# A ScalarE reduction that reads PSUM instead of the copied tile, in the edge loop of a graph network

## Chip, cores and metric

One core of one Trainium2 chip runs the whole program. The metric is the device time in microseconds (us), the median of several executions. The engines are TensorE (PE; PEld is its weight load), VectorE (DVE), ScalarE (ACT), GpSimd (POOL) and SyncE (SP, which only issues transfers). Each works through its own instruction list in order and waits on semaphores for the others.

## What is computed

Two graph layers over 6250 nodes and 200000 edges, sorted by destination, width 256, all in float32. The part that matters here is the per-edge work of the second layer:

```python
npj  = relu(layer_norm(x @ Wp + bp, gp, betap))            # 6250 x 20
kron = einsum('ea,ek->eak', npj[src], npj[dst])            # 200000 x 400
kron = relu(layer_norm(kron @ Wk + bk, gk, betak))         # 200000 x 256
kron_feat = segment_sum(kron, dst)
logits = relu(concat(x[dst], x[src]) @ We + be)
a = softmax of logits over the edges of each dst
context = relu(segment_sum((x @ Wn + bn)[src] * a, dst))
```

Before it comes the first layer (weighted messages, scatter-add, a linear map, layer norm) and after it a GRU, two layer norms and a residual per node.

## The kernel before

The program runs in stages: sorting and maps, the messages of the first layer, the node tables, the **edge stage** (which the change touches), and the last stage per node.

In the edge stage the edges lie in 164 groups of SG = 16 tiles of 128 edges. A group is cut in ST = 4 quads of G = 4 tiles; a quad is written (g, u, s), group, ring slot and place s = 0 to 3 in its group, and tile i of a group is tile j of quad s, i = 4s + j. All engines loop over turns of UN = 4 groups, that is 16 quads, 41 turns in all (the first one unrolled). In one step each engine handles several quads at different depths: `here` is the quad whose gathered rows are taken up, `turned` the one before it and `main` the one before that; `one` and `two` are the groups one and two before the group of `main`.

For each tile:

- POOL gathers 128 rows of the node table from HBM by an indirect transfer (L872), 16 in a group, into a ring of 4 groups. SP loads the matrix that belongs to the tile's destinations.
- DVE forms `products` (L1566) for a quad, PE transposes them (`turn_products`, L1806), ACT copies the transposes out of PSUM (`evacuate`, L1028).
- PE multiplies by the loaded matrix (`linear`, L1977; each product is two recorded instructions) into one of three PSUM banks, `bank_of(i)`, taken in turn. Column 0 is the logit, columns 1 to 256 the Kronecker feature. The semaphore `e_h` counts these.
- The bank is copied to SBUF (`hgb`): tiles j = 0, 1, 2 of a quad by DVE (`copied`, L1577, counted in `e_hg`), tile j = 3 by ACT (`copied`, L1049, counted in `e_hga`). A bank may be overwritten by the product three tiles on once its copy is counted.
- ACT squares the 256 features of the copied tile and sums them (`square`, L1041; in the trace an ACTIVATE and an ACTIVATION_READ_ACCUMULATOR). This is the variance. `e_sq` counts the squares.
- For a whole group ACT takes the square root (`deviations`, L1054), DVE its reciprocal (`reciprocals`, L1647), and DVE scales and clips each tile (`clipped`, L1641). PE sums clipped tiles by destination (L1986) and weighted node rows (L1995).

The softmax runs beside this, spread over the steps: DVE's `logits`, `row_max`, `slot_max` (ending with `dif`, L1610), `weighted_onehots`, `slot_weights`; ACT's `slot_exponentials` (at s = 1) and `exponentials` (at s = 2); PE's small transposes, such as `turn_logits`, which waits for the slot exponentials.

The order within a step is written out by hand. PE: linear(main, 1), turn_products(turned), linear(main, 2), linear(main, 3), small products of the softmax, linear(turned, 0), sums of earlier groups. DVE: copied(main, 0), copied(main, 1), a softmax piece, products(here), copied(main, 2), a softmax piece, four clipped tiles of group `one`; at s = 2 of main a step starts with L1552 and L1556, and the loop turn closes just before one in four of these.

Of the kernel before, what the change touches and what calls it, by code (L numbers as in the profile page):

```python
# [25 lines left out]
D = 256  # L26
K = 20
G = 4
# [8 lines left out]
HC = D + 1  # L37
# [4 lines left out]
SG = 16  # L42
ST = SG // G
UN = 4
ROUND = 1.5 * (1 << 23)
TINY = 1e-20
BY_ACT = (3,)
BY_DVE = tuple(j for j in range(G) if j not in BY_ACT)
GD, GA = len(BY_DVE), len(BY_ACT)
LANES = G  # L50

ALU = mybir.AluOpType
ACT = mybir.ActivationFunctionType
# [47 lines left out]
def gnn_program(nc, io, V, E, EP):  # L101
# [30 lines left out]
    with ExitStack() as ctx:  # L132
        def sb(name, shape, dt=F32):
            return ctx.enter_context(nc.sbuf_tensor(name, shape, dt))

        def sem(name):
            return ctx.enter_context(nc.semaphore(name))
# [17 lines left out]
        ps = ctx.enter_context(nc.psum_tensor("ps", [P, 8, 512], F32))  # L155
# [6 lines left out]
        def cutter(arena):  # L162
# [97 lines left out]
        hgb = c(2, SG, MSG + 1)  # L260
# [51 lines left out]
        junk = sb("junk", [P, 2, HC])  # L312
# [46 lines left out]
        e_idx, e_oh, e_a, e_t, e_at, e_h, e_sq, e_sd, e_rs, e_hg, e_clip = (sem("e_" + n) for n in (  # L359
            "indices", "onehots", "products", "turned", "turned_sbuf", "linear", "squares", "deviation", "rstd",  # L360
            "copied", "clipped"))
        e_hga = sem("e_copied_by_scalar")
# [47 lines left out]
        def tiles_of(engine, tiles, g, n):  # L410

            _, v = nc.values_load_multi_w_load_instructions(
                tiles[0:1, bass.ds(g, n)], engines=[engine], min_val=0, max_val=NT - 1,
                skip_runtime_bounds_check_because="the map is clamped to the last tile")
            return v

        def first_rows(firsts, g, n):

            _, v = nc.values_load_multi_w_load_instructions(
                firsts[0:1, bass.ds(g, n)], engines=[ENG.SP], min_val=0, max_val=E,  # L420
                skip_runtime_bounds_check_because="the rows are clamped to the edges' number")
            return v
# [14 lines left out]
        def past(engine, sem, n):  # L437

            if not isinstance(n, int) or n > 0:
                engine.wait_ge(sem, n)  # L440
# [14 lines left out]
        def bank_of(i):  # L455
            return 2 if i == SG - 1 else 1 + i % 3

        def last_in_bank(i):

            return {0: 4, 1: 2, 2: 4, SG - 1: 2}.get(i, 3)  # L460

        def quad(it, k):

            if isinstance(it, int) and it * UN * ST + k < 0:
                return None
            return it * UN + k // ST, (k // ST) % UN, k % ST

        def earlier(it, main, n):

            g, u, _ = main  # L470
            return None if isinstance(it, int) and g < n else (g - n, (u - n) % UN)
# [427 lines left out]
        def _(act):  # L899
# [123 lines left out]
            def evacuate(q):  # L1023
                g, u, s = q
                n = g * ST + s
                act.wait_ge(e_t, n + 1)
                past(act, e_h, (n - 1) * G)
                nc.scalar.activation(prods_t[0:KM, s % 2, :], ps[0:KM, 0, :], ACT.Copy).then_inc(e_at, 1)  # L1028

            def square(q, j):  # L1030
                g, u, s = q
                i = s * G + j
                t = g * SG + i
                if j in BY_DVE:
                    act.wait_ge(e_hg, g * (ST * GD) + (s * GD + BY_DVE.index(j) + 1))
                else:
                    act.wait_ge(e_hga, g * (ST * GA) + (s * GA + BY_ACT.index(j) + 1))
                past(act, e_sq, t - 1)
                if i == 0:
                    past(act, e_sd, g - 1)  # L1040
                nc.scalar.activation(junk[:, i % 2, 0:D], hgb[:, u % 2, i, 1:HC], ACT.Square, scale=1.0 / 16,  # L1041
                                     accum_out=var[:, u % 2, i:i + 1]).then_inc(e_sq, 1)

            def copied(q, j):
                g, u, s = q
                i = s * G + j
                act.wait_ge(e_h, g * SG + (i + 1))
                past(act, e_pk, (g - 2) * SG + (i + 1))
                nc.scalar.activation(hgb[:, u % 2, i, 0:HC], ps[:, bank_of(i), 0:HC], ACT.Copy).then_inc(e_hga, 1)  # L1049

            def deviations(g, b):
                act.wait_ge(e_sq, (g + 1) * SG)
                past(act, e_rs, g - 1)
                nc.scalar.activation(std[:, b, :], var[:, b, :], ACT.Sqrt, bias=eps_c[:, :]).then_inc(e_sd, 1)  # L1054

            def exponentials(g, b):
                act.wait_ge(e_mr, g + 1)
                past(act, e_t2, g)
                nc.scalar.activation(e1, ps[:, 6, 0:P], ACT.Exp, scale=-1.0, bias=mrow[:, b:b + 1]).then_inc(e_e1, 1)

            def slot_exponentials(g, b):
                act.wait_ge(e_dif, g + 1)
                nc.scalar.activation(fac[0:QN, :], dif[0:QN, :], ACT.Exp)
                past(act, e_t4, g)
                nc.scalar.activation(ex_c[0:QN, :], ps[0:QN, 6, 0:P], ACT.Exp, scale=-1.0,  # L1065
                                     bias=mold[0:QN, b:b + 1]).then_inc(e_exc, 1)

            def context_rows(g):
                act.wait_ge(e_pc, (g + 1) * SG)
                past(act, e_k2, 2 * g)  # L1070
                nc.scalar.activation(ps_c, ps[:, 5, 0:MSG], ACT.Copy).then_inc(e_ps, 1)

            def kron_rows(g):
                act.wait_ge(e_pk, (g + 1) * SG)
                past(act, e_k2, 2 * g - 1)
                nc.scalar.activation(ps_k, ps[:, 4, 0:MSG], ACT.Copy).then_inc(e_ps, 1)

            def edge_functions(it):
                for k in range(UN * ST):
                    main, turned = quad(it, k - 2), quad(it, k - 1)  # L1080
                    if main is None:
                        if turned is not None:
                            evacuate(turned)
                        continue
                    g, u, s = main
                    one, two = earlier(it, main, 1), earlier(it, main, 2)
                    evacuate(turned)
                    square(main, 0)
                    if s == 0 and one is not None:
                        deviations(one[0], one[1] % 2)  # L1090
                    if s == 1 and two is not None:
                        kron_rows(two[0])
                    if s == 2 and two is not None:
                        context_rows(two[0])
                    square(main, 1)
                    if s == 1 and two is not None:
                        slot_exponentials(two[0], two[1] % 2)
                    copied(main, 3)
                    if s == 2 and one is not None:
                        exponentials(one[0], one[1] % 2)  # L1100
                    square(main, 2)
                    square(main, 3)

            edge_functions(0)
            with act.Fori(1, NS // UN) as it:
# [47 lines left out]
        def _(dve):  # L1153
# [417 lines left out]
            def copied(q, j):  # L1571
                g, u, s = q
                i = s * G + j
                dve.wait_ge(e_h, g * SG + (i + 1))
                if j == 0:
                    past(dve, e_pk, (g - 2) * SG + (i + G))
                nc.vector.tensor_copy(hgb[:, u % 2, i, 0:HC], ps[:, bank_of(i), 0:HC]).then_inc(e_hg, 1)  # L1577

            def all_copied(g):
                dve.wait_ge(e_hg, (g + 1) * (ST * GD))  # L1580
                dve.wait_ge(e_hga, (g + 1) * (ST * GA))

            def logits(g, u):
                all_copied(g)
# [217 lines left out]
        def _(pe):  # L1802
# [44 lines left out]
            for ic in range(2):  # L1847
                for oc in range(2):
                    i = 2 * ic + oc
# [14 lines left out]
            with pe.Fori(0, NGM // 4) as it:  # L1864
                nt = tiles_of(ENG.PE, block_tile, it * (4 * G), 4 * G)
                for u in range(4):
                    g, q = it * 4 + u, u % 2
# [97 lines left out]
            def linear(q, j):  # L1965
                g, u, s = q
                i = s * G + j
                t = g * SG + i
                if j == 0:
                    pe.wait_ge(e_at, g * ST + s + 1)  # L1970
                    pe.wait_ge(e_mld[s], 16 * G * (g + 1))
                quads, r = divmod(i - last_in_bank(i), G)
                if r in BY_DVE:
                    past(pe, e_hg, g * (ST * GD) + (quads * GD + BY_DVE.index(r) + 1))
                else:
                    past(pe, e_hga, g * (ST * GA) + (quads * GA + BY_ACT.index(r) + 1))
                mm(ps[:, bank_of(i), 0:HC], prods_t[0:KM, s % 2, j * P:(j + 1) * P], m_ring[0:KM, i, :],  # L1977
                   start=True, stop=True).then_inc(e_h, 1)

# [204 lines left out]
```

## Time and profile before

| what | value |
|---|---|
| median of 3 runs | 8344.35 us (8341.23 to 8357.87) |
| the profiled execution's own time | 8344.35 us |
| its span in the profile | 8342.8 us |
| busy over the span: PE, DVE, ACT, POOL | 72%, 65%, 45%, 65% |
| edge stage in the trace, about | 4250 to 7620 us |
| mean granted TensorE clock over the span | 0.807 of full speed |

The shares are averages over stages with different limits, so the edge stage has to be read by itself. The trace lists every instruction with its start and length, and for idle time of an engine what ended it; "issue" is a wait for nothing that the profile shows, such as the engine fetching its next instructions.

### The profile page before, as it was taken

What the parts mean: (1) busy time and instruction counts of PE and PEld (TensorE: products, weight loads), DVE (VectorE), ACT (ScalarE), POOL (GpSimd) and SP (SyncE); (2) the same over time, 40 slices, a digit from 0 to 9 for tenths busy, and PEclk for the clock granted to TensorE, in tenths of its full rate; (3) what the DMA queues carried; (4) which work ended last, traced back from release to release, by engine and by line L of the source; (5) the groups of instructions that cost most, each with busy time, mean ns of one, the idle gap of its engine ahead of it and who ended that gap; (6) DMA issues with size and microseconds to landing.
All of it is one profiled execution on the core that took longest, in us unless ns stands there. A gap on an engine that the chain in (4) does not pass through costs nothing. (4 is left out here: it accounts for less than half of the span.)

```text
span 8342.8 us, 165191 instructions
## 1 busy us (share of the span) xinstructions
PE 5976.0 (72%) x30417; PEld 3860.1 (46%) x30418; DVE 5439.6 (65%) x18468; ACT 3758.4 (45%) x10876; POOL 5388.9 (65%) x4486
## 2 busy tenths in 40 slices
PE   5056666666666666667767878887888788887998
PEld 4044444444444444433334545454555455454444
DVE  8454444444444444445558888888888888886777
ACT  4022222222222222223346767676767676675333
POOL 0078888888888888732247777777777777775000
PEclk9566666666666666666679999999999999999888
DMA  3267777777777777767778888888888888886100
GB/s 140 62 104 103 103 102 103 102 104 103 105 102 103 103 104 103 97 205 279 281 227 226 227 224 229 224 229 223 227 225 227 224 229 225 227 226 183 33 19 18
DMA packets 1305699, 1331.04 MB, mean 160 GB/s; under 512 B 395583, under 2 KB 1175205, under 8 KB 1290425
## 3 DMA queue, kind: packets, MB, share of 16 engines
q0 software_dynamic: 370640, 628.26, 40.3%
q1 hardware_dynamic: 929504, 671.42, 29.9%
q10 hardware_dynamic: 5124, 27.73, 0.8%
q14 instruction: 419, 3.43, 0.1%
q8 instruction: 12, 0.20, 0.0%
HBM read 885.57 MB, written 441.17 MB: 159 GB/s over the span
## 5 line engine op out<-in xcount | busy, mean ns | idle before, releaser
L872 POOL DMA_INDIRECT arena_n<-tab_dram,idxs x2624 | 2564.8, 977 | 854.2 <-issue 753.1
L816 POOL DMA_INDIRECT lane_dram<-arena_e,idxq x1616 | 2616.2, 1619 | 524.4 <-issue 439.9
L1977 PE MATMUL ps<-arena_n 126*128 126x257 f32 x5234 | 1635.8, 411 | 465.3 <-DVE arena_e L1577 444.3
L1876 PE MATMUL ps<-arena_n,arena_r 128*128 x3232 | 1369.3, 597 | 355.5 <-ACT arena_r L956 355.5
L1977 PEld LDWEIGHTS ps<-arena_n 126*128 126x128 f32 x5234 | 869.5, 194 | 903.9 <-DVE arena_e L1577 611.1
L1876 PEld LDWEIGHTS ps<-arena_n,arena_r 128*128 128x128 f32 x3232 | 934.6, 303 | 642.8 <-issue 453.4
L1041 ACT ACTIVATE junk<-arena_e 128x256 f32<-128x256 f32 x2616 | 1067.6, 412 | 273.8 <-DVE arena_e L1577 273.0
L1870 PE MATMUL ps<-oh 128*128 128x128 f32 x3232 | 654.1, 365 | 742.8 <-DVE oh L1385 711.4
L1641 DVE SCALAR_TENSOR_TENSOR arena_e<-arena_e,rstd,ps 128x256 f32<-128x256 f32 x2608 | 1075.3, 475 | 31.6 <-DVE rstd L1647 31.1
L960 ACT ACTIVATE arena_e<-ps 128x256 f32<-128x256 f32 x1616 | 621.3, 384 | 1017.7 <-PE ps L1876 1001.1
L1157 DVE TENSOR_SCALAR recq<-arena_n 128x16 f32 (+1 forms) x404 | 74.5, 184 | 1457.6 <-POOLq L821 1451.0
L1870 PEld LDWEIGHTS ps<-oh 128*128 128x128 f32 x3232 | 558.5, 260 | 982.2 <-DVE oh L1385 940.7
L1577 DVE COPY arena_e<-ps 128x257 f32<-128x257 f32 x1962 | 780.3, 419 | 61.2 <-PE ps L1977 60.2
L956 ACT ACTIVATE arena_r<-ps 128x512 f32<-128x512 f32 x404 | 241.2, 597 | 1238.0 <-PE ps L1870 1132.3
L1028 ACT ACTIVATE arena_n<-ps 126x512 f32<-126x512 f32 x655 | 391.2, 597 | 738.5 <-PE ps L1806 584.0
L1806 PE MATMUL ps<-ident,arena_n 128*126 128x128 f32 (+1 forms) x3109 | 545.0, 279 | 218.7 <-ACT arena_n L1065 195.1
L1806 PEld LDWEIGHTS ps<-ident,arena_n 128*126 128x126 f32 (+1 forms) x3109 | 407.7, 143 | 378.7 <-issue 301.2
L1566 DVE TENSOR_TENSOR arena_n<-arena_n,oh 128x504 f32<-128x504 f32 x656 | 445.7, 679 | 145.4 <-DMA arena_n<-tab_dram,idxs 101.9
L1041 ACT ACTIVATION_READ_ACCUMULATOR junk<-arena_e 128x1 f32 x2616 | 505.7, 193 | 0.0
L1389 DVE SCALAR_TENSOR_TENSOR junk<-arena_e,recq,arena_n 128x128 f32<-128x128 f32 x1616 | 470.3, 346 | 0.0
L1986 PE MATMUL ps<-arena_e,oh 128*32 128x257 f32 x5216 | 468.3, 403 | 0.0
L1385 DVE TENSOR_SCALAR oh<-arena_e,recq 128x128 f32<-128x128 f32 x1616 | 449.4, 379 | 0.0
(316 smaller groups left out, 7484.6 us busy)
## 6 DMA issues: line engine op xcount, KB each, us to landing
arena_n<-m_dram SPq DMA_DIRECT2D x2624, 126.5 KB
arena_e<-src_dram SPq DMA_DIRECT2D x1616, 64.0 KB
m_dram<-arena_e SPq DMA_DIRECT2D x49, 1413.5 KB, 4.8
m_dram<-arena_e SPq DMA_DIRECT2D x49, 1285.0 KB, 4.5
arena_n<-tab_dram,idxs POOLq DMA_INDIRECT x2624
hist_dram<-arena_r SPq DMA_DIRECT2D x163, 253.0 KB
arena_n<-rec_dram SPq DMA_DIRECT2D x1616, 2.0 KB
lane_dram<-arena_e,idxq POOLq DMA_INDIRECT x1616
```

The costliest lines, as they stand in the source:

```text
L816: nc.gpsimd.indirect_dma_start(out=lane_dram, in_=msgs[:, u, j, :], in_offset=None, out_offset=bass.IndirectOffsetOnAxis(ap=idxq[:, u, j:j ...
L872: nc.gpsimd.indirect_dma_start(out=feat[:, u, i, :], out_offset=None, in_=tab_dram, in_offset=bass.IndirectOffsetOnAxis(ap=idxs[:, u, i:i ...
L960: nc.scalar.activation(msgs[:, u, j, :], ps[:, 2 + j, 0:D], ACT.Copy).then_inc(m_msg, 1)
L1041: nc.scalar.activation(junk[:, i % 2, 0:D], hgb[:, u % 2, i, 1:HC], ACT.Square, scale=1.0 / 16, accum_out=var[:, u % 2, i:i + 1]).then_inc ...
L1389: ins = stt(out=junk[:, j // 2, (j % 2) * P:(j % 2 + 1) * P], in0=src_row[:, u, j * P:(j + 1) * P], scalar=r[:, j, 0:1], in1=earlier_of, o ...
L1577: nc.vector.tensor_copy(hgb[:, u % 2, i, 0:HC], ps[:, bank_of(i), 0:HC]).then_inc(e_hg, 1)
L1641: stt(out=h, in0=h, scalar=rstd[:, u % 2, i:i + 1], in1=floor, op0=ALU.mult, op1=ALU.max).then_inc(e_clip, 1)
L1806: return nc.tensor.transpose(out, src, ident[:, :])
L1870: ins = mm(ps[:, q, j * P:(j + 1) * P], oh[:, q, j * P:(j + 1) * P], oh[:, 2 + q, j * P:(j + 1) * P], start=True, stop=True)
L1876: mm(ps[:, 2 + j, 0:D], oh_t[:, q, j * P:(j + 1) * P], at(x_all, nt[u * G + j], D, MSG), start=True, stop=True).then_inc(m_x, 1)
L1977: mm(ps[:, bank_of(i), 0:HC], prods_t[0:KM, s % 2, j * P:(j + 1) * P], m_ring[0:KM, i, :], start=True, stop=True).then_inc(e_h, 1)
L1986: mm(ps[32 * j:32 * (j + 1), 4, 0:MSG], oh[:, u, 32 * i:32 * (i + 1)], hgb[:, u % 2, i, 1:1 + MSG], start=(s == 0), stop=(s == ST - 1)).th ...
```

## The change

ACT's square of a tile reads the PSUM bank directly, ahead of the copy, instead of the copied tile. It waits for the product (`e_h`) and no longer for the copy. Both copies now follow the square of their tile: DVE's `copied` waits for `e_sq` in place of `e_h`, ACT's own copy (tile j = 3) comes after its square in ACT's order. PE's wait for a free bank stays on the copies' counts. In ACT's order the square of tile 0 moves to the step before (`square(turned, 0)`, after linear(turned, 0)) and the copy of tile 3 goes to the end of the step.

```diff
-BY_ACT = (3,)
-BY_DVE = tuple(j for j in range(G) if j not in BY_ACT)
-GD, GA = len(BY_DVE), len(BY_ACT)
+GD = G - 1
...
             def square(q, j):
-                if j in BY_DVE:
-                    act.wait_ge(e_hg, g * (ST * GD) + (s * GD + BY_DVE.index(j) + 1))
-                else:
-                    act.wait_ge(e_hga, g * (ST * GA) + (s * GA + BY_ACT.index(j) + 1))
+                act.wait_ge(e_h, t + 1)
                 past(act, e_sq, t - 1)
...
-                nc.scalar.activation(junk[:, i % 2, 0:D], hgb[:, u % 2, i, 1:HC], ACT.Square, scale=1.0 / 16,
+                nc.scalar.activation(junk[:, i % 2, 0:D], ps[:, bank_of(i), 1:HC], ACT.Square, scale=1.0 / 16,
                                      accum_out=var[:, u % 2, i:i + 1]).then_inc(e_sq, 1)
-            def copied(q, j):
+            def copied(q):
                 g, u, s = q
-                i = s * G + j
-                act.wait_ge(e_h, g * SG + (i + 1))
+                i = s * G + GD
                 past(act, e_pk, (g - 2) * SG + (i + 1))
...
                         if turned is not None:
                             evacuate(turned)
+                            square(turned, 0)
                         continue
...
                     evacuate(turned)
-                    square(main, 0)
+                    square(main, 1)
                     if s == 0 and one is not None:
                         deviations(one[0], one[1] % 2)
                     if s == 1 and two is not None:
                         kron_rows(two[0])
                     if s == 2 and two is not None:
                         context_rows(two[0])
-                    square(main, 1)
+                    square(main, 2)
                     if s == 1 and two is not None:
                         slot_exponentials(two[0], two[1] % 2)
-                    copied(main, 3)
                     if s == 2 and one is not None:
                         exponentials(one[0], one[1] % 2)
-                    square(main, 2)
                     square(main, 3)
+                    square(turned, 0)
+                    copied(main)
...
             def copied(q, j):          # DVE
-                dve.wait_ge(e_h, g * SG + (i + 1))
+                dve.wait_ge(e_sq, g * SG + (i + 1))
```

The remaining edits rewrite the same counts of `e_hg` and `e_hga` without the two tuples; their values stay.

## Rows read from the trace of the kernel before

**Rows 1.** The page's first line.

```profile
span 8342.8 us, 165191 instructions
```

**Rows 2.** Stretches: length, busy time per engine, granted clock, share of DMA, GB/s.

```profile
4250.00:7620.00 3370.00, 2696.26 (x19521) 1683.66 (x19521) 2772.65 (x8133) 2336.79 (x7833) 2564.83 (x2624) 0.97 0.83 226
...
6066.00:6071.00 5.00, 4.04 (x17) 2.14 (x18) 4.68 (x15) 3.10 (x12) 3.78 (x5) 0.66 0.68 177
```

**Rows 3.** Instructions by line, 4600 to 7400 us: busy, mean ns, idle before.

```profile
L872 POOL DMA_INDIRECT arena_n<-tab_dram,idxs x2185 | 2135.4, 977 | 665.7 <-issue 626.1 <-PE ps L1995 23.8 <-DVE arena_n L1566 13.4
...
L1041 ACT ACTIVATE junk<-arena_e 128x256 f32<-128x256 f32 x2187 | 892.6, 412 | 215.4 <-DVE arena_e L1577 215.1
...
L1049 ACT ACTIVATE arena_e<-ps 128x257 f32<-128x257 f32 x547 | 205.4, 376 | 16.9 <-PE ps L1977 10.2
```

**Rows 4.** Waits, 4600 to 7400 us: total us, times, longest us.

```profile
DVE idxs L1552 <- issue: 91.9, 34, 3.6
DVE arena_n L1566 <- DMA arena_n<-tab_dram,idxs: 60.5, 56, 1.9
...
POOL arena_n L872 <- PE ps L1995: 23.8, 78, 0.3
```

**Rows 5.** Timeline (start, length), DVE's L1552, which comes once in a group.

```profile
4423.20 0.24 DVE L1552 COPY idxs<-arena_r 128x16 int32 x1 [3.09 <-issue]
...
6020.38 0.25 DVE L1552 COPY idxs<-arena_r 128x16 int32 x1
...
6039.71 0.25 DVE L1552 COPY idxs<-arena_r 128x16 int32 x1
...
7539.73 0.17 DVE L1552 COPY idxs<-arena_r 128x16 int32 x1 [1.97 <-issue]
```

**Rows 6.** Timeline, the step s = 2.

```profile
6020.52 0.60 PE L1806 MATMUL ps<-ident,arena_n 128*126 128x128 f32 x4
...
6020.63 0.75 DVE L1577 COPY arena_e<-ps 128x257 f32<-128x257 f32 x2
...
6021.24 0.60 ACT L1028 ACTIVATE arena_n<-ps 126x512 f32<-126x512 f32 x1 [0.44 <-PE ps L1806]
6021.74 0.41 ACT L1041 ACTIVATE junk<-arena_e 128x256 f32<-128x256 f32 x1
6022.05 0.19 ACT L1041 ACTIVATION_READ_ACCUMULATOR junk<-arena_e 128x1 f32 x1
```

**Rows 7.** Timeline, in the step s = 0.

```profile
6013.28 0.31 ACT L1054 ACTIVATE std<-var,eps_c 128x16 f32<-128x16 f32 x1
6013.49 0.40 ACT L1041 ACTIVATE junk<-arena_e 128x256 f32<-128x256 f32 x1
6013.62 0.25 DVE L1647 RECIPROCAL rstd<-std 128x16 f32<-128x16 f32 x1 [1.42 <-ACT std L1054]
...
6014.07 1.66 DVE L1641 SCALAR_TENSOR_TENSOR arena_e<-arena_e,rstd,ps 128x256 f32<-128x256 f32 x4 [0.20 <-DVE rstd L1647]
```

**Rows 8.** Timeline, around the start of a step s = 3.

```profile
6002.76 0.42 DVE L1577 COPY arena_e<-ps 128x257 f32<-128x257 f32 x1
...
6003.85 0.70 PE L1977 MATMUL ps<-arena_n 126*128 126x257 f32 x2
...
6005.10 0.60 ACT L1028 ACTIVATE arena_n<-ps 126x512 f32<-126x512 f32 x1 [0.19 <-PE ps L1806]
...
6005.43 0.75 DVE L1577 COPY arena_e<-ps 128x257 f32<-128x257 f32 x2
```

**Rows 9.** Timeline, at a turn of the loop (steps s = 2 and s = 3).

```profile
6066.39 0.60 ACT L1028 ACTIVATE arena_n<-ps 126x512 f32<-126x512 f32 x1 [3.35 <-issue]
6066.47 0.76 DVE L1577 COPY arena_e<-ps 128x257 f32<-128x257 f32 x2
...
6070.78 0.75 DVE L1577 COPY arena_e<-ps 128x257 f32<-128x257 f32 x2
...
6071.54 0.60 ACT L1028 ACTIVATE arena_n<-ps 126x512 f32<-126x512 f32 x1 [2.02 <-PE ps L1806]
```

More of the change, by code:

```diff
@@ L1580, in all_copied @@
                 dve.wait_ge(e_hg, (g + 1) * (ST * GD))
-                dve.wait_ge(e_hga, (g + 1) * (ST * GA))
+                dve.wait_ge(e_hga, (g + 1) * ST)
             def logits(g, u):
@@ L1972, in linear @@
                 quads, r = divmod(i - last_in_bank(i), G)
-                if r in BY_DVE:
-                    past(pe, e_hg, g * (ST * GD) + (quads * GD + BY_DVE.index(r) + 1))
+                if r < GD:
+                    past(pe, e_hg, g * (ST * GD) + (quads * GD + r + 1))
                 else:
-                    past(pe, e_hga, g * (ST * GA) + (quads * GA + BY_ACT.index(r) + 1))
+                    past(pe, e_hga, g * ST + (quads + 1))
                 mm(ps[:, bank_of(i), 0:HC], prods_t[0:KM, s % 2, j * P:(j + 1) * P], m_ring[0:KM, i, :],
```

## Prediction, made before the changed kernel ran

> **What bounds the kernel now.** I read the busy shares by stretch first, because the page's averages mix stages. The change touches only the edge stage, 4250 to 7620 us [rows 2]. In it DVE is busy 2772.65 of 3370 us (82%), POOL 2564.83 (76%), PE 80%, ACT 69%, and the granted clock is 0.97. No engine reaches 90%, so shares don't name the limit.
>
> Next the instructions by line. A gather on POOL takes 977 ns, and the 665.7 us of idle time before 2185 of them are nearly all "issue", about 0.30 us each [rows 3]. So POOL spends (2135.4 + 665.7) / 2185 = 1.28 us on each, back to back. Its waits for other engines are never longer than 0.3 us [rows 4], which is that same gap: POOL is never held up. 64 gathers of a loop turn (4 groups) cost 82.0 us.
>
> Then the pace. DVE's L1552 comes once a group. From the start of one turn at 4423.20 to that of another at 7539.73 are 38 turns: 3116.53 / 38 = 82.01 us per turn [rows 5], POOL's own figure. But two marks that follow each other inside a turn are only 19.33 us apart [rows 5], and so are 69 of the 163 such pairs (within 0.04 us): that is the pace of the loop of PE, ACT and DVE when nothing is missing. Once a turn DVE stops for "issue", 91.9 / 34 = 2.70 us [rows 4]. So the compute loop by itself needs 4 x 19.33 + 2.70 = 80.0 us, and the remaining 2.0 us per turn are waits for POOL's rows; some stand openly before `products` (60.5 us in 56 waits, [rows 4]). **The edge stage is bound by POOL, but the compute loop has only 0.50 us of slack per group.** Whatever the change adds beyond that is paid, 164 groups long, 41 turns.
>
> **The change, part by part.**
>
> *The square itself* moves from SBUF to PSUM. No row shows a square out of PSUM. Bounds: as now, 412 ns, or like ACT's copy of 257 columns out of PSUM, 376 ns [rows 3]. I keep 0.41 and note -0.04 as the other end. A square is complete 0.50 us after it starts (6021.74 to 6022.05 + 0.19, [rows 6]). The count `e_sq` may rise there, or already when the main part hands over, 0.31 us after the start; I take 0.50, as the sum is only then written, and keep 0.31. ACT has 31% idle time, so what it saves gains nothing by itself. Nothing is removed from POOL or DVE, PE keeps its products, no transfer is moved.
>
> *DVE's copies wait for ACT.* This is the added wait. Behind a copy that stands in DVE's queue stand the softmax piece, `products`, the next copy and four clipped tiles, and PE waits for these through its banks. I go through the four steps of a group with ACT's new order: evacuate, square 1, extras, square 2, extras, square 3, square 0 of the next quad, copy 3. Copy 0 is safe in all steps, since its square comes in the step before. Copy 1 now waits for evacuate and square 1.
>
> Step s = 2. DVE's two copies start at 6020.63, the second 0.33 us later (0.75 for both, the last one lasting 0.42), at 6020.96. ACT's evacuation starts only at 6021.24, because PE's transposes for it run until 6020.52 + 0.60 [rows 6]. These are late through a chain that the change doesn't shorten: `dif` on DVE at s = 1, then ACT's slot exponentials, then `turn_logits` on PE, which waits for them and stands ahead of this step's product 1 and transposes. So square 1 starts at 6021.24 + 0.50 = 6021.74 (there the next ACT instruction starts now), is counted at 6022.24 at the latest, and copy 1 starts near 6022.22 (I put 0.04 for the signal, as from 6013.28 + 0.31 to 6013.62 in [rows 7], and take 0.06 off because ACT reaches the slot exponentials a little earlier when it no longer waits for a copy at s = 1, an estimate). Stall: 6022.22 - 6020.96 = **1.26 us**. The old order hid this: there copy 1 needed only the product.
>
> Step s = 0. Copy 1 waits here too, but that is not what decides, because DVE stands 1.42 us for the deviation now [rows 7]. Square 2 stands behind `deviations` in ACT's order, so it starts at 6013.49 as the first square after the root does now, and is complete 0.50 later, at 6013.99. Copy 2, which is long done by then now, can start at 6014.03. Then come 0.33 for the copy and 0.45 from the reciprocal to the first clip (6013.62 to 6014.07, [rows 7]): the clips start at 6014.81 instead of 6014.07, **0.74 us** late. The old wait of 1.42 us doesn't vanish; it becomes a wait for the square.
>
> Step s = 3 costs nothing in an ordinary group. The copy at 6002.76 ends 1.26 later than now, at 6004.44; product 1 (now at 6003.85) follows it at 6004.48, the evacuation 1.25 after that as now, at 6005.73, and square 1 is counted at 6006.73. Copy 1, due at 6005.43 + 0.33 + 1.26 = 7.02 past 6000, is covered by 0.29 us [rows 8]. Step s = 1 is alike: product 1 there, too, runs as soon as copy 2 of s = 0 lets it, while DVE has four clips and three small logits instructions to do. If that thin cover is gone, each 0.1 us costs 0.1 us a group, 16 us in all. ACT's copy 3 ends 0.7 to 1.3 us later in a step, but PE needs it only for the second product of the next step (for the first one at a group's start), which in this walk comes later still; if not, PE would wait by the difference.
>
> So an ordinary group needs 19.33 + 1.26 + 0.74 = 21.33 us.
>
> The group at the loop's turn differs. ACT evacuates at 6066.39, DVE copies at 6066.47 [rows 9]: copy 1 stalls 6066.39 + 0.50 + 0.50 + 0.04 - 6066.80 = 0.63 us. Right after, the clock stands at 0.66 over 5 us [rows 2], so PE is slow and the next evacuation comes at 6071.54, 0.76 us after DVE's copies at 6070.78 [rows 9]. Moved by some 0.13 us (an estimate: the product of the next quad starts just after copy 1 now), its square is counted at 6072.71; copy 1, then due at 6071.74, stalls 0.97 us. With the 0.74: 2.34 us.
>
> **Sum.** A turn: 80.0 + 3 x 2.00 + 2.34 = 88.4 us, and POOL's 82.0 no longer binds. (88.36 - 82.01) x 41 = **+260 us**. On the profiled span of 8342.8 us [rows 1] that is 8603; its own time is 1.55 us above the span and equals the median shown, so 8604 us.
>
> Ends: with `e_sq` at 0.31 instead of 0.50 and squares 0.04 quicker, a group saves 0.5 us, so 86.4 and +178; without the second stall at the turn, 85.4 and +138: 8482. If the late evacuation seen at the turn shows in s = 3 of every group, 3 x 0.97 more per turn, +380: 8724.
>
> One rule bears on whether the wait could be let go. The Trainium skill, "PSUM — Partial Sum Buffer", section "PSUM bank collisions raise a hardware error", says that two engines must not touch one bank of a partition in the same cycle, two reads included. By it the square stands in full before the copy, and the sum is as above; if the two reads could overlap, with the copy gated by the product alone, nothing would be added. No row of this trace shows two engines reading one bank.
>
> **Rivals.**
>
> 1. *Not slower: the waits fit in the slack.* POOL's 82.0 us stays the bound as long as the compute loop grows by less than 0.50 us per group. For it: ACT idles 31%, and its squares no longer wait 215.1 us for copies [rows 3]. Against it: the evacuation that must precede square 1 at s = 2 alone starts after the copy does now [rows 6]. Time: 8344. Chance 0.09.
> 2. *Only one of the two stalls.* With that of s = 2 and the turn alone, 80.0 + 3 x 1.26 + 1.60 = 85.4, +139: 8483. With that of s = 0 alone, 83.0, +40: 8384. What speaks for it: in s = 0 DVE's work between copy 1 and the clips might settle otherwise. Chance 0.10.
> 3. *The clock falls.* New gaps on PE, above all at s = 0 while copy 1 waits, could bring the lower level that the turn shows in part (0.66 on the mean, between the levels of 1.2 and 2.4 GHz, [rows 2]) into other steps: 8724 and above. Against: PE is busy 80% at a mean of 0.97 now [rows 2], and the longer turn would only take this to 2696 / (3370 + 260) = 74%. Chance 0.08.
> 4. *Faster.* POOL is untouched, so a gain needs quicker gathers: their mean is 977 ns, and if DVE's pauses took 30 ns from each, 2624 x 0.03 = 79 us less, while the loop of 80.0 us would still have to fit. Chance 0.03.
>
> **How the numbers follow.** The forecast has 0.70. The range of 8480 to 8725 runs between the ends above; it leaves out rivals 1 and 4 and parts of 2 and 3, under 2 in 10. About 0.2% is what a measurement of this kernel tells from no change (17 us). Faster 0.03; within 0.2% 0.09; slower 0.88.
>
> **What would show it.** Right: marks of L1552 21.0 to 21.6 us apart inside a turn; DVE's L1577 waiting for ACT's square, some 1.2 us once a group at s = 2 and again at s = 0; POOL's gathers now waiting for PE or DVE by microseconds; no waits of `products` for gathers. Wrong: marks still 19.3 to 20 us apart with POOL unheld (rival 1), no wait at s = 0 or s = 2 (rival 2), a granted clock under 0.9 in the stage (rival 3). What would make the prediction wrong is an evacuation that comes earlier than I think, or a square counted earlier.

## Result: slower by 1.6%

The changed kernel takes 8485.7 us (median of 4 runs, 8474.03 to 8493.34), the kernel before, beside it, 8347.36 us (8341.23 to 8357.87): ratio 1.0164, 95% interval 1.0146 to 1.0181, or +138 us. The sign and the main mechanism, DVE's copies waiting for ACT's squares, came as forecast, and the time lies in the range, at its lower edge; the forecast of +260 us was nearly twice too much.

The first line of the page of the changed kernel, and its edge stage as one stretch (the columns as in [rows 2]):

```profile
span 8481.9 us, 164788 instructions
```

```profile
4250.00:7760.00 3510.00, 2740.83 (x19522) 1716.36 (x19522) 2788.50 (x8132) 2257.61 (x7837) 2553.57 (x2618) 0.97 0.80 216
```

The stage is some 140 us longer with nearly the same instructions. DVE is busy 16 us more than in [rows 2], PE 45 us more, ACT 79 us less, and the clock is still 0.97. DVE's idle time grew from 597 to 722 us, so on DVE most of the added time is waiting.

The changed kernel's waits from 4600 to 7400 us, to be set against [rows 4] (DVE's L1552 is L1547 here, its copy L1572, ACT's square L1036, POOL's gather L870):

```profile
DVE arena_e L1572 <- ACT junk L1036: 389.9, 414, 2.8
POOL arena_n L870 <- PE ps L1990: 177.9, 249, 6.7
...
DVE idxs L1547 <- issue: 78.6, 32, 3.3
```

The new wait is there: DVE's copies stand 390 us for ACT's square, 414 times in some 131 groups, about three times a group. POOL, which nothing held up before, now waits for PE up to 6.7 us at a time: it has filled its ring of four groups and the rest of the engines don't keep up. The wait of `products` for gathers (60.5 us in [rows 4]) is gone from this list.

The marks that [rows 5] show, in the changed kernel's timeline of DVE:

```profile
4418.42 0.17 DVE L1547 COPY idxs<-arena_r 128x16 int32 x1 [2.98 <-issue]
...
6005.09 0.17 DVE L1547 COPY idxs<-arena_r 128x16 int32 x1
...
6025.38 0.25 DVE L1547 COPY idxs<-arena_r 128x16 int32 x1
...
7678.75 0.17 DVE L1547 COPY idxs<-arena_r 128x16 int32 x1 [2.70 <-issue]
```

Two marks inside a turn are 20.29 us apart instead of 19.33. A turn takes 3260.33 / 38 = 85.80 us instead of 82.01. From the first mark of the stage to the last it took 148 us more (4241.25 to 7741.08, before 4248.97 to 7600.66); the stage of this execution starts some 8 us earlier, and the span grew by 139.

The step s = 2 in the changed kernel's timeline, with the end of s = 1 before it ([rows 6] show the same place):

```profile
6021.79 0.22 ACT L1036 ACTIVATION_READ_ACCUMULATOR junk<-ps 128x1 f32 x1
6022.03 1.28 ACT L1057 ACT_TABLE_LOAD   x1
6022.71 0.16 DVE L1605 TENSOR_TENSOR dif<-mold,mks 126x1 f32<-126x1 f32 x1
6023.32 0.20 ACT L1057 ACTIVATE fac<-dif 126x1 f32<-126x1 f32 x1
...
6024.57 0.60 PE L1801 MATMUL ps<-ident,arena_n 128*126 128x128 f32 x4
...
6025.29 0.60 ACT L1026 ACTIVATE arena_n<-ps 126x512 f32<-126x512 f32 x1 [0.50 <-PE ps L1801]
6025.63 0.42 DVE L1572 COPY arena_e<-ps 128x257 f32<-128x257 f32 x1
6025.78 0.38 ACT L1036 ACTIVATE junk<-ps 128x256 f32<-128x256 f32 x1
...
6026.29 0.43 DVE L1572 COPY arena_e<-ps 128x257 f32<-128x257 f32 x1 [0.24 <-ACT junk L1036]
```

Copy 1 stands for square 1 here, but the stall is 6026.29 - 6025.96 = 0.33 us. The evacuation starts 0.34 us ahead of copy 0; before it started 0.61 us behind it [rows 6]. The reason is in the second and third line: ACT's table load, which the slot exponentials need, begins 0.68 us *before* `dif` begins on DVE, 0.02 us after ACT's last square. The same place in the kernel before, where it began 0.26 us after the start of `dif`, also 0.02 us after a square:

```profile
6017.72 0.16 DVE L1610 TENSOR_TENSOR dif<-mold,mks 126x1 f32<-126x1 f32 x1
6017.77 0.19 ACT L1041 ACTIVATION_READ_ACCUMULATOR junk<-arena_e 128x1 f32 x1
6017.98 1.28 ACT L1063 ACT_TABLE_LOAD   x1
```

The step s = 0 of the changed kernel, to be read against [rows 7]:

```profile
6014.12 0.42 DVE L1572 COPY arena_e<-ps 128x257 f32<-128x257 f32 x1
6016.30 0.43 DVE L1572 COPY arena_e<-ps 128x257 f32<-128x257 f32 x1 [1.76 <-ACT junk L1036]
...
6017.80 0.37 ACT L1036 ACTIVATE junk<-ps 128x256 f32<-128x256 f32 x1
6018.06 0.19 ACT L1036 ACTIVATION_READ_ACCUMULATOR junk<-ps 128x1 f32 x1
...
6018.28 0.43 DVE L1572 COPY arena_e<-ps 128x257 f32<-128x257 f32 x1 [0.58 <-ACT junk L1036]
...
6019.06 1.65 DVE L1636 SCALAR_TENSOR_TENSOR arena_e<-arena_e,rstd,ps 128x256 f32<-128x256 f32 x4 [0.20 <-DVE rstd L1642]
```

Copy 1 waits 1.76 us for square 1, copy 2 another 0.58 us for square 2, and the clips start 4.94 us after copy 0. Before, copy 0 of that step was this line, and the clips started at 6014.07, 4.39 us later [rows 7]:

```profile
6009.68 0.42 DVE L1577 COPY arena_e<-ps 128x257 f32<-128x257 f32 x1
```

So s = 0 costs 0.55 us. 19.33 + 0.33 + 0.55 is 20.21; the remaining 0.1 us lies in s = 3, and its cause stays open.

The group at the loop's turn, steps s = 2 and s = 3, in a turn close to the mean; [rows 9] show such steps of the kernel before:

```profile
7420.09 0.43 DVE L1572 COPY arena_e<-ps 128x257 f32<-128x257 f32 x1
7420.94 0.42 DVE L1572 COPY arena_e<-ps 128x257 f32<-128x257 f32 x1 [0.42 <-ACT junk L1036]
...
7424.92 0.42 DVE L1572 COPY arena_e<-ps 128x257 f32<-128x257 f32 x1
7425.44 0.60 ACT L1026 ACTIVATE arena_n<-ps 126x512 f32<-126x512 f32 x1 [2.01 <-PE ps L1801]
...
7426.44 0.42 DVE L1572 COPY arena_e<-ps 128x257 f32<-128x257 f32 x1 [1.10 <-ACT junk L1036]
```

At s = 2, copy 1 stalls 7420.94 - 7420.09 - 0.33 = 0.52 us; over 39 turns the mean is 0.52 us, and in 9 of them there is no stall (0.63 in the forecast's sum). At s = 3 the evacuation is late by PE, as forecast, and copy 1 stalls 1.19 us, on the mean of the turns 1.17 us (0.97 in the forecast's sum).

### The profile page after: what moved, and what is told of

The parts are those of the page before. It is cut to its first block, busy times and chain, and to the rows that moved or that the text cites. A ratio compares the mean times of both kernels' runs of the same rounds, so it can differ in the third digit from the quotient of the medians.

```text
span 8481.9 us, 164788 instructions
## 1 busy us (share of the span) xinstructions
PE 5999.0 (71%) x30417; PEld 3879.9 (46%) x30418; DVE 5458.2 (64%) x18468; ACT 3678.6 (43%) x10878; POOL 5374.7 (63%) x4486
## 4 chain that ended last, share of the span: by engine, by line
PE 30%; issue 23%; DVE 18%; DMA 9%; POOL 9%; ACT 8%; DVEq 1%; SPq 1%; ACTq 1%; POOLq 0%; PEldq 0%
POOL lane_dram L814 8%; PE ps L1972 7%; DMA lane_dram<-arena_e,idxq 6%; PE ps L1801 4%; PE ps L1871 4%; ACT junk L1036 3%; PE ps L1990 3%; DVE arena_e L1636 3%; DVE arena_e L1572 3%; PE ps L1981 3%; PE ps L1865 2%; ACT L1057 1%; DMA m_dram<-arena_e 1%; PE ps L1885 1%; PE ps L2025 1%
## 5 line engine op out<-in xcount | busy, mean ns | idle before, releaser
L870 POOL DMA_INDIRECT arena_n<-tab_dram,idxs x2624 | 2559.4, 975 | 983.3 <-issue 683.8
L1972 PE MATMUL ps<-arena_n 126*128 126x257 f32 x5234 | 1687.1, 416 | 688.0 <-DVE arena_e L1572 678.0
L1572 DVE COPY arena_e<-ps 128x257 f32<-128x257 f32 x1962 | 801.1, 421 | 494.9 <-ACT junk L1036 494.5
L1036 ACT ACTIVATE junk<-ps 128x256 f32<-128x256 f32 x2617 | 985.6, 382 | 300.0 <-PE ps L1972 299.1
L1036 ACT ACTIVATION_READ_ACCUMULATOR junk<-ps 128x1 f32 x2617 | 536.8, 205 | 0.0
```

Of the source, the lines that this page charges most:

```text
L870: nc.gpsimd.indirect_dma_start(out=feat[:, u, i, :], out_offset=None, in_=tab_dram, in_offset=bass.IndirectOffsetOnAxis(ap=idxs[:, u, i:i ...
L1036: nc.scalar.activation(junk[:, i % 2, 0:D], ps[:, bank_of(i), 1:HC], ACT.Square, scale=1.0 / 16, accum_out=var[:, u % 2, i:i + 1]).then_in ...
```

## Experiments

Two explanations stood against each other. **A**: the loop of PE, ACT and DVE became the bound, because the copies wait for squares that stand behind the evacuation and the square root in ACT's order; the stall at s = 2 came out small because the table load no longer follows `dif`. **B**: the loss lies elsewhere, as in ACT's late copy of tile 3 or in a lower rate of PE, and the order of squares, evacuation and root doesn't matter. (The root is the square root of `deviations` with the table load ahead of it.)

| kernel | median, us | kernel before beside it | ratio (95%) |
|---|---|---|---|
| e1 changed, table load held behind `dif` | 8793.97 | 8343.85 | 1.0537 (1.0519 to 1.0554) |
| e2 changed, deviations first | 8504.89 | 8343.85 | 1.019 (1.0173 to 1.0207) |
| e3 changed, square 1 first | 8337.83 | 8343.85 | 0.9993 (0.9983 to 1.0002) |
| e4 changed, both | 8320.64 | 8343.85 | 0.9968 (0.9955 to 0.998) |
| e5 before, half the gathers | 8246.31 | 8339.98 | 0.989 (0.9875 to 0.9905) |
| e6 changed, half the gathers | 8444.33 | 8339.98 | 1.0124 (1.0108 to 1.0139) |
| e7 changed, both, half the gathers | 8132.37 | 8339.98 | 0.9753 (0.9738 to 0.9768) |
| e9 before, deviations first | 8329.1 | 8339.98 | 0.9986 (0.9977 to 0.9995) |

**e1: the table load held back.**

```diff
+                    if s == 1 and two is not None:
+                        act.wait_ge(e_dif, two[0] + 1)
                     square(main, 2)
                     if s == 1 and two is not None:
                         slot_exponentials(two[0], two[1] % 2)
```

> The changed kernel with ACT's wait for dif (the count e_dif) put ahead of square 2 at s = 1, so that the table load of the slot exponentials can't run before dif is there. Theory A (the stall at s = 2 came out at 0.29 us instead of 1.26 because this table load now runs 0.7 us before dif is ready): the table load moves from 6022.03 to about 6023.4 in a group like that, the slot exponentials, the logits' transpose and the evacuation follow 1.36 us later, copy 1 at s = 2 stalls about 1.6 us, a group takes 21.6 us instead of 20.30, in three of four groups: +167 us, 8650 us. Theory B (the s = 2 chain doesn't set the pace; the loss lies in the late copy of tile 3 or in PE's lower rate): no change, 8486 us within 15.

A group now takes 21.83 us where nothing else disturbs it (40 of the 163 gaps between marks), near A's 21.6. The timeline of e1 at the same place, `dif` and the table load:

```profile
6018.79 0.16 DVE L1607 TENSOR_TENSOR dif<-mold,mks 126x1 f32<-126x1 f32 x1
...
6019.61 1.28 ACT L1057 ACT_TABLE_LOAD   x1
```

and in the step s = 2 of the group before it:

```profile
6001.79 0.43 DVE L1574 COPY arena_e<-ps 128x257 f32<-128x257 f32 x1 [1.61 <-ACT junk L1036]
```

and PE's transpose of the logits, behind the table load above:

```profile
6021.51 0.30 PE L1803 MATMUL ps<-ident,arena_n 128*128 128x128 f32 x1 [2.00 <-ACT arena_n L1059]
```

The load starts 0.82 us after `dif` starts, PE's transpose waits 2.00 us for the slot exponentials (0.50 in the changed kernel), and copy 1 stands 1.61 us. That settles the chain: dif, table load, slot exponentials, logits' transpose, product 1, transposes, evacuation, square 1, copy 1. The kernel lost more than A's +167 us, 308. The stretch of e1 from 4600 to 7400 us shows why it could:

```profile
4600.00:7400.00 2800.00, 2109.00 (x14392) 1331.80 (x14390) 2074.09 (x5997) 1675.40 (x5754) 1898.80 (x1918) 0.93 0.74 199
```

PE is busy 75% and is granted 0.93, not 0.97. Of the 78 groups that don't border on a turn, 38 have a mean clock above 0.98 and take 21.83 us, 40 have a lower one and take 22.5 us. So a falling clock, rival 3 of the forecast, shows in e1, with its longer gaps on PE; it didn't show in the changed kernel.

**e2: deviations first.**

```diff
+                    if s == 0 and one is not None:
+                        deviations(one[0], one[1] % 2)
                     evacuate(turned)
                     square(main, 1)
-                    if s == 0 and one is not None:
-                        deviations(one[0], one[1] % 2)
```

> The changed kernel with ACT's deviations (table load and square root) put ahead of the evacuation at s = 0, into the 2.1 us in which ACT waits for the transposes. Theory A (at s = 0 the clips are late because square 2 stands behind the root): copy 2 no longer waits, the clips start 0.66 us earlier, a group takes 19.65 us; a turn falls from 85.8 to 83.2 us: 8380 to 8400 us. Theory B (late copy of tile 3, PE's rate): 8486 us within 15.

Neither: 8504.89, a little slower than the change, and a group at 20.3 us as there. The timeline of e2, DVE in s = 0 and s = 1:

```profile
6025.90 0.42 DVE L1572 COPY arena_e<-ps 128x257 f32<-128x257 f32 x1
6028.08 0.42 DVE L1572 COPY arena_e<-ps 128x257 f32<-128x257 f32 x1 [1.76 <-ACT junk L1036]
...
6030.18 1.66 DVE L1636 SCALAR_TENSOR_TENSOR arena_e<-arena_e,rstd,ps 128x256 f32<-128x256 f32 x4 [0.20 <-ACT arena_e L1043]
...
6033.18 0.43 DVE L1572 COPY arena_e<-ps 128x257 f32<-128x257 f32 x1 [0.35 <-ACT junk L1036]
```

The clips do start 0.66 us earlier (4.28 us after copy 0 instead of 4.94), just as expected. But it is given back: copy 1 of s = 1, which didn't wait in the changed kernel, now stands 0.35 us, and that of s = 2 stands 0.41 where it stood 0.24. Copy 1 of s = 0 is as late as ever (1.76), and linear(turned, 0) on PE needs the bank that it frees; behind it stand the sums, the next product 1, the transposes and the next evacuation. So two chains of nearly one length run through s = 0, one by the root and one by square 1 and PE, and shortening that of the root alone gained nothing.

**e3: square 1 first.**

```diff
-                    evacuate(turned)
                     square(main, 1)
+                    evacuate(turned)
```

> The changed kernel with square 1 ahead of the evacuation in ACT's order. Theory A (copy 1 waits for ACT because the evacuation and so PE's transposes stand ahead of square 1): the stall of 0.29 at s = 2 and that of 1.3 us at s = 3 after the loop's turn go, copy 1 at s = 0 comes 1.0 us earlier but the clips there stay where they are, as copy 2 still waits for square 2 behind the root; a group takes 20.0 us, a turn 83.6: 8400 to 8425 us. Theory B: 8486 us within 15.

8337.83, better than expected and the same as the kernel before within 0.2%. A group takes 19.63 us, a turn 82.05. Timeline of e3, s = 0:

```profile
6008.91 0.42 DVE L1572 COPY arena_e<-ps 128x257 f32<-128x257 f32 x1
6010.19 0.43 DVE L1572 COPY arena_e<-ps 128x257 f32<-128x257 f32 x1 [0.86 <-ACT junk L1036]
...
6012.81 0.43 DVE L1572 COPY arena_e<-ps 128x257 f32<-128x257 f32 x1 [1.22 <-ACT junk L1036]
...
6013.59 1.65 DVE L1636 SCALAR_TENSOR_TENSOR arena_e<-arena_e,rstd,ps 128x256 f32<-128x256 f32 x4 [0.20 <-DVE rstd L1642]
```

Copy 1 comes 0.9 us earlier; copy 2 still waits for the root, but the clips start 4.68 us after copy 0, not 4.94, since the chain through PE shortened and the root comes earlier with it. One swap of two lines takes back all of the loss. The late copy of tile 3 is still there in e3, and the order did matter, so B is out.

That e3 takes the time of the kernel before is no sign that POOL binds it again. From 4600 to 7400 us `products` doesn't wait for gathers at all, and POOL is held up:

```profile
POOL arena_n L870 <- PE ps L1990: 64.5, 167, 4.1
```

So the loop of PE, ACT and DVE still sets the pace of e3, and that its turn is as long as POOL's in the kernel before is, as far as these rows show, a coincidence. e3 also shows what the slot exponentials wait for, now that the squares come still earlier:

```profile
6015.80 1.28 ACT L1057 ACT_TABLE_LOAD   x1
6017.27 0.16 DVE L1605 TENSOR_TENSOR dif<-mold,mks 126x1 f32<-126x1 f32 x1
6017.46 0.20 ACT L1057 ACTIVATE fac<-dif 126x1 f32<-126x1 f32 x1 [0.37 <-DVE dif L1605]
```

The load is over 0.19 us before `dif` starts, and the activation stands for `dif`.

**e4: both.** Deviations, square 1, evacuation, in this order; the edit is e2's and e3's together.

> The changed kernel with deviations first and square 1 ahead of the evacuation, both of the edits before. Theory A: the compute loop needs 18.3 to 18.8 us a group, less than POOL's 20.5, so POOL's gathers bind again: 82.0 us a turn, 8345 us within 15, the same as the kernel before, although its own loop is quicker than that one's 19.33. Theory B: 8486 us within 15.

8320.64: A had 8345 within 15, so it is quicker than that, and the quickest of the kernels that gather everything. An undisturbed group takes 18.3 us, as A has it, and POOL's gathers bind: POOL is never held up for more than 0.3 us, and `products` waits 88.5 us for gathers. How far their pace moved is in the line of the gather in e4, with the first and last start:

```profile
L870 POOL DMA_INDIRECT arena_n<-tab_dram,idxs x2624: 942/946/1465, 4249.5 to 7600.8; - x188
```

and in the kernel before:

```profile
L872 POOL DMA_INDIRECT arena_n<-tab_dram,idxs x2624: 942/946/1450, 4250.2 to 7612.9; - x188
```

3351.3 us against 3362.7 us, while the median gather is the same 946 ns; the mean one from 4600 to 7400 us takes 974 ns instead of 977. Why is open.

**e5, e6, e7: what is left when POOL can't bind.** Half of the edge stage's gathers are left out after the first turn: odd tiles keep the rows gathered in the first turn, so the sums are over other data, with the same instructions on PE, ACT and DVE. The edit, on the kernel before, the changed one and e4:

```diff
+                        if not is_zero(it) and i % 2:
+                            continue
                         nc.gpsimd.indirect_dma_start(
                             out=feat[:, u, i, :], out_offset=None, in_=tab_dram,
...
-                dve.wait_ge(e_feat[u % 2][s], it * (32 * G) + 16 * G * (u // 2 + 1))
+                dve.wait_ge(e_feat[u % 2][s], 16 * G * (u // 2 + 1) if is_zero(it)
+                            else it * (16 * G) + 16 * G + 8 * G * (u // 2 + 1))
```

> The kernel before with half of the edge stage's gathers left out after the first turn (odd tiles then use the rows of the first turn), so that POOL can't bind. What is left is the compute loop by itself. If POOL's gathers bind the kernel before with 2.0 us of slack a turn, the turn falls from 82.0 to 80.0 to 80.6 us: 8265 to 8290 us. If POOL doesn't bind, nothing moves: 8344 us within 15.

> The changed kernel with the same half of the gathers left out. If its loop of PE, ACT and DVE binds, and not POOL, nothing moves: a turn stays at 85.8 us, 8470 to 8490 us, about 200 us above the kernel before with half of the gathers. If gathers still cost it time, it falls by as much as that one.

> The changed kernel with deviations first and square 1 ahead of the evacuation, and with half of the gathers left out. If only the order of ACT's instructions makes the change slow, its loop runs at 18.3 us a group and 76.5 us a turn: 8100 to 8170 us, below the kernel before with half of the gathers. If the added wait itself keeps a price, it stays at or above that one, 8265 us.

The marks of e5, 38 turns apart:

```profile
4410.88 0.17 DVE L1554 COPY idxs<-arena_r 128x16 int32 x1 [2.25 <-issue]
...
7449.71 0.17 DVE L1554 COPY idxs<-arena_r 128x16 int32 x1 [1.58 <-issue]
```

3038.83 / 38 = 79.97 us: the loop of the kernel before when POOL doesn't hold it, which the forecast put at 80.0. The time, 8246.31, is 19 us below what was expected, the turn is not. e6 stays 198 us above e5, as expected, but falls 41 us below the changed kernel, where nothing was to move; its undisturbed groups stay at 20.3 us, and what it gains is at the loop's turn: a mean stop of 1.95 us for "issue" at the mark instead of 2.46, and 21.9 us instead of 22.4 for the group behind it. In e5 the stop is shorter too. Why that stop is longer with all gathers stays open. The marks of e7:

```profile
4401.84 0.17 DVE L1549 COPY idxs<-arena_r 128x16 int32 x1 [2.86 <-issue]
...
7337.33 0.17 DVE L1549 COPY idxs<-arena_r 128x16 int32 x1 [2.88 <-issue]
```

2935.49 / 38 = 77.25 us, 114 us less in all than e5. With its instructions in a fitting order the changed kernel's loop is no slower than the old one of e5. But e7 has the early root, which e5 has not, so this isn't the gain of the PSUM read alone; the old order with the early root and half of the gathers was not run.

**e9: the kernel before with deviations first.** The edit is that of e2, on the old order.

> The kernel before with deviations ahead of the evacuation at s = 0, nothing else. Its DVE waits 1.42 us a group for the reciprocal; that goes, the loop falls below 18.5 us a group, and POOL binds alone. If what made the reordered changed kernel faster than the one before is only more slack below POOL's pace, this gives the same, 8310 to 8335 us; if the square out of PSUM is what gains there, 8344 us within 10.

8329.1, in the stated band. The quickest groups fall to 17.9 to 18.2 us (34 of the 163 gaps), yet a turn takes 81.83 us, as in e4: POOL binds, and `products` waits for gathers far more than the 60.5 us in [rows 4].

```profile
DVE arena_n L1566 <- DMA arena_n<-tab_dram,idxs: 161.1, 131, 3.1
```

So a gain of 0.14% is to be had without the change. Its ratio, 0.9986, and e4's, 0.9968, come from two different sets of runs and their intervals overlap; that the square out of PSUM adds something of its own to e4 isn't shown, and e9's quickest groups are no longer than e4's 18.3 us.

## Why the prediction was right in sign and too high in size

1. *POOL binds at 82.0 us a turn, the compute loop needs 80.0, the slack is 0.50 us a group.* That POOL binds is right: in e4 and e9 the turn stays at 81.83 us although a group needs 1 us less. (e3's 82.05 us are no such case.) That e5 gives 79.97 us is luck in part. Its stop is 1.94 us, not 2.70, and the group behind the stop takes 20.09 us on the mean instead of 19.32, a cost of the turn that the forecast's 4 x 19.33 + 2.70 has at nothing. The slack may also be less than the 2.04 us a turn that e5 shows, as e6 too falls by about 1.0 us a turn, where POOL doesn't bind: between 1.0 and 2.0 us a turn, an estimate.
2. *The stall at s = 2, 1.26 us.* The step that was mis-sized: 0.33 us in the line above, 0.9 us a group too much in three groups a turn. The forecast had the chain and its order right, but took only 0.06 us off for ACT's coming earlier. It took the slot exponentials to follow `dif` at the old distance, with the table load (1.28 us) between them. But that load starts right behind ACT's second square of s = 1, and this one stood behind DVE's copies; the change frees these squares, the load runs ahead of `dif`, and the slot exponentials start as soon as the load is over. e1, which puts the load back behind `dif`, brings the stall of 1.6 us and groups of 21.83 us; the forecast had 21.33. The Trainium skill, "ScalarE: Activation LUTs", section "Step-by-step: what each stage is for", says that the load is placed right before the activation that needs it; the trace agrees, and e3 shows that the wait for `dif` belongs to the activation, with the load ahead of it.
3. *The turn's group: 0.63 us at s = 2 and 0.97 us at s = 3.* Measured 0.52 and 1.17 on the mean, near enough, but for the first by luck in part: the forecast took ACT's lead from the one turn of [rows 9], where the evacuation starts 0.08 us ahead of DVE's copies. On the median of 39 turns it starts 0.73 us behind them, and in the changed kernel 0.15 us ahead, a shift of the size that the earlier table load brings in the ordinary groups.
4. *s = 0 costs 0.74 us.* Measured 0.55: the square out of PSUM takes 0.45 us until counted, not 0.50, and the evacuation and the root come a little earlier. But "copy 1 waits here too, but that is not what decides" was wrong: e2 removed the cause that the forecast named and gained nothing, since copy 1 holds up the next step through PE; e3 brought copy 1 forward, and the group fell to 19.63 us.
5. *The count of a square rises when the sum is written.* Right: copy 2 in s = 0 starts at 6018.28, 0.03 us after 6018.06 + 0.19.
6. *The sum.* 88.4 us a turn forecast, 85.8 measured; 2.6 us x 41 = 107 us of the 122 us between +260 and +138. The three ordinary groups take 0.96 us more than before instead of 2.00, 3.1 us a turn less than forecast; what is left for the turn's group is 85.80 - 80.02 - 2.88 = 2.90 us instead of 2.34. The time falls into the range, but not by what its lower end stands for: 8482 was a turn without its second stall, and rival 2's 8483 a group without the stall of s = 0. Both stalls are there; they are smaller.
7. *The rivals.* The waits didn't fit in the slack, both stalls are there, and the clock stayed at 0.97; that it can fall is what e1 shows. A copy beside the square, gated by the product alone, was not tried.

## What to carry to other kernels

A wait that moves from one engine to another costs what stands ahead of its producer in *that* engine's order, not what the producer takes: the square takes 0.45 us, but an evacuation, PE's transposes and a table load stood before it, and swapping two lines of ACT's order took all of the loss back. Before an order is changed, find the slack that the bounding engine leaves to the others (here by leaving out half of its work, which also shortened the stop at the loop's turn and so shows an upper bound), and look for the second chain of about the same length: e2 shortened one of two and gained nothing. An instruction that follows its input by a hair need not have waited for it: look for what its own engine did until then.

## What the runs showed of the hardware that was not expected

- ACT's table load runs ahead of the semaphore wait of the activation it serves: it began 0.68 us before `dif` began on DVE. A switch of tables cost 1.28 us, with no visible pause ahead of it (6021.79 + 0.22 = 6022.01, the load at 6022.03) or behind it (6022.03 + 1.28 = 6023.31, the exponential at 6023.32). The same page of the Trainium skill, section "What ACT_TABLE_LOAD costs", gives about 1283 ns for the load and a drain of about 1380 ns for every switch; the first agrees, the second doesn't show here.
- A square of 128x256 takes 382 ns out of PSUM against 412 ns out of SBUF [rows 3]. The lines of the changed kernel's page:

```profile
L1036 ACT ACTIVATE junk<-ps 128x256 f32<-128x256 f32 x2617 | 985.6, 382 | 300.0 <-PE ps L1972 299.1
...
L1036 ACT ACTIVATION_READ_ACCUMULATOR junk<-ps 128x1 f32 x2617 | 536.8, 205 | 0.0
```
- Half the gathers also shorten the stop at the loop's turn, 2.72 to 1.94 us on the mean between the kernel before and e5. The cause is open.
